# Four kinds of products of a chunked delta-rule scan write only their own columns

### What is the reference?

```python
def step(state, inp):                       # b = 8, h = 16, i = j = 16, float32
    q_t, k_t, v_t, a_t, b_t = inp
    state = a_t[..., None, None] * state
    stored = jnp.einsum('bhij,bhj->bhi', state, k_t)
    delta = b_t[..., None] * (v_t - stored)
    state = state + jnp.einsum('bhi,bhj->bhij', delta, k_t)
    o_t = jnp.einsum('bhij,bhj->bhi', state, q_t)
    return (state, o_t)
_, outs = jax.lax.scan(step, state0, (qT, kT, vT, aT, bT))     # 1024 tokens
...
out = out * jax.lax.rsqrt(var + 1e-06) * rms_w
x = x + ga * (out * jax.nn.silu(h @ Wgate) @ Wout)
...                                          # second norm, router, experts
```

### Which lines change?

Each product has its own columns only.

In the kernel before, the read and add products have a moving operand of 48 columns that is read twice, so that 96 columns are written: 48 to the unit's own place, 48 to a spare place of the bank behind the last unit. A delta product repeats its 16 columns six times and writes them from its own place onwards over the places of the units that follow, which are written again by their own products. A gram product takes the keys of its own and the two next units, 96 columns. In the kernel after, each writes 48, 48, 16 and 32 columns, its own. The weights, the order of the instructions, their number and the waits are as before.

```diff
--- before.py
+++ after.py
@@ -929,18 +929,6 @@
 
 
 
-                    def twice(h_, j):
-
-                        return rec_block[h_][:, j:HU + 1:HU - j, :]
-
-                    def repeated(ap):
-                        return bcast(ap.unsqueeze(1), [P, WIDE // (3 * C), 3 * C])
-
-                    def window(ap, u, end=None):
-                        per = ap.shape[-1]
-                        stop = u + WIDE // per
-                        return ap[:, u:stop if end is None else min(stop, end)]
-
                     def step(n, k):
                         r, kr = n - LAG_REC, slot(k, LAG_REC)
                         o, ko = n - LAG_OUT, slot(k, LAG_OUT)
@@ -961,8 +949,8 @@
                                 wait(pe, "sdiag_done", *half(r - 1, h_))
                                 for j in range(HU):
                                     u = h_ * HU + j
-                                    ins = pe.matmul(twice(h_, j), s_diag[:, u].rearrange("p g i -> p (g i)"),
-                                                    repeated(mk4[:, kr, u, GK:GQ + 1, :].rearrange("p a i -> p (a i)")),
+                                    ins = pe.matmul(rec_block[h_][:, j, :], s_diag[:, u].rearrange("p g i -> p (g i)"),
+                                                    mk4[:, kr, u, GK:GQ + 1, :].rearrange("p a i -> p (a i)"),
                                                     start=False, stop=False, skip_group_check=True)
                                 ins.then_inc(M["read_mm"], 1)
                         if act_on(c):
@@ -1001,8 +989,8 @@
                                 if h_ == 1:
                                     wait(pe, "ap_done", min(c, NCH) - 1)
                                 for u in range(h_ * HU, h_ * HU + HU):
-                                    ins = pe.matmul(window(d_units[h_], u % HU), t_diag2[:, kr % 2, u].rearrange("p g i -> p (g i)"),
-                                                    bcast(rhs[:, u:u + 1, :], [P, WIDE // C, C]), start=True, stop=True)
+                                    ins = pe.matmul(d_units[h_][:, u % HU, :], t_diag2[:, kr % 2, u].rearrange("p g i -> p (g i)"),
+                                                    rhs[:, u, :], start=True, stop=True)
                                 ins.then_inc(M["delta_mm"], 1)
                             if h_ == 0 and act_on(o):
                                 wait(pe, "osq_done", o)
@@ -1030,8 +1018,8 @@
                                 for j in range(HU):
                                     u = h_ * HU + j
                                     moving = ap4[:, kr, u].rearrange("p a i -> p (a i)")
-                                    ins = pe.matmul(twice(h_, j), d_diag[:, u].rearrange("p g i -> p (g i)"),
-                                                    repeated(moving), start=False, stop=True,
+                                    ins = pe.matmul(rec_block[h_][:, j, :], d_diag[:, u].rearrange("p g i -> p (g i)"),
+                                                    moving, start=False, stop=True,
                                                     skip_group_check=True)
                                 ins.then_inc(M["add_mm"], 1)
 
@@ -1070,8 +1058,8 @@
                             wait(pe, "ap_done", c - 1)
                             keys = mk4[:, kc_, :, KF:QF + 1, :].rearrange("p u a i -> p u (a i)")
                             for u in range(U):
-                                ins = pe.matmul(window(gram, u, U), k_diag2[:, kc_ % 2, u].rearrange("p g i -> p (g i)"),
-                                                window(keys, u, U), start=True, stop=True)
+                                ins = pe.matmul(gram[:, u, :], k_diag2[:, kc_ % 2, u].rearrange("p g i -> p (g i)"),
+                                                keys[:, u, :], start=True, stop=True)
                             ins.then_inc(M["gram_done"], 1)
                         if act_on(c):
 
```

### What did one profiled run look like?

The page is one execution under the profiler, slowest core; times in us unless marked ns, Lnnn a source line. Parts: engine busy times, 40 slices in busy tenths (PEclk is TensorE's granted clock), DMA queues, the critical chain, the costliest instruction groups (busy, mean ns, idle before and its releaser), DMA issues. The chain is left out here.

```text
span 2510.9 us, 52953 instructions
## 1 busy us (share of the span) xinstructions
PE 2270.2 (90%) x18501; PEld 2183.4 (87%) x18501; DVE 1882.2 (75%) x4934; ACT 1288.5 (51%) x3437; POOL 999.8 (40%) x1072
## 2 busy tenths in 40 slices
PE   3699999999999999999999999728999999999998
PEld 2599889898898898899898998718999999999997
DVE  2589989899999999999999998568645554554543
ACT  2445555555555555555555554225445555554543
POOL 2233343443443443443443433134444444444443
PEclk7799999999999999999999999858999999999999
DMA  1112222222222222222122221132223332333222
GB/s 58 26 37 44 41 52 46 41 52 45 42 52 41 45 51 44 44 52 44 42 52 43 44 47 40 29 108 70 39 42 77 83 75 45 77 54 65 45 43 28
DMA packets 346696, 125.57 MB, mean 50 GB/s; under 512 B 280944, under 2 KB 339776, under 8 KB 346304
## 3 DMA queue, kind: packets, MB, share of 16 engines
q1 hardware_dynamic: 321344, 88.48, 15.9%
q0 software_dynamic: 25088, 33.70, 8.3%
HBM read 54.69 MB, written 33.88 MB: 35 GB/s over the span
## 5 line engine op out<-in xcount | busy, mean ns | idle before, releaser
L1729 POOL DMA_INDIRECT out_dram<-ys,row_col x128 | 213.5, 1668 | 396.9 <-DVE ys L1429 377.4
L1033 PE MATMUL rec_banks<-ap,d_diag 128*128 128x96 f32 x2048 | 248.4, 281 | 75.9 <-DVE d_diag L760 75.9
L1033 PEld LDWEIGHTS rec_banks<-ap,d_diag 128*128 128x128 f32 x2048 | 240.0, 196 | 88.2 <-issue 88.1
L1597 PE MATMUL bank<-w_hi,act_hi 128*128 128x256 f32 x1024 | 288.3, 282 | 0.0
L1599 PE MATMUL bank<-w_hi,act_lo 128*128 128x256 f32 x1024 | 288.2, 281 | 0.0
L1598 PE MATMUL bank<-w_lo,act_hi 128*128 128x256 f32 x1024 | 288.2, 281 | 0.0
L1401 DVE TENSOR_TENSOR act_lo<-act_full,act_hi 128x512 fp32r<-128x512 f32 x256 | 174.0, 690 | 114.5 <-ACT act_hi L1529 112.5
L1073 PE MATMUL gram<-mk,k_diag 128*128 128x96 f32 (+2 forms) x2048 | 250.6, 283 | 1.2 <-DMA k_diag<-k_pair 1.2
L1073 PEld LDWEIGHTS gram<-mk,k_diag 128*128 128x128 f32 x2048 | 245.1, 200 | 3.1 <-DMA k_diag<-k_pair 3.1
L964 PE MATMUL rec_banks<-mk,s_diag 128*128 128x96 f32 x2048 | 246.5, 273 | 1.3 <-DVE s_diag L242 1.3
L964 PEld LDWEIGHTS rec_banks<-mk,s_diag 128*128 128x128 f32 x2048 | 239.0, 192 | 1.9 <-DVE s_diag L242 1.9
(11 more groups left out here) (286 smaller groups left out, 6686.9 us busy)
## 6 DMA issues: line engine op xcount, KB each, us to landing
k_diag<-k_pair SPq DMA_DIRECT2D x256, 64.0 KB, 2.3
t_diag<-t_pair SPq DMA_DIRECT2D x128, 128.0 KB, 3.5
w_raw<-in_L_ffn_w_dram SPq DMA_DIRECT2D x16, 1024.0 KB
x<-in_L_attn_x_dram SPq DMA_DIRECT2D x64, 128.0 KB
xr<-in_L_attn_x_dram SPq DMA_DIRECT2D x64, 128.0 KB
out_dram<-x SPq DMA_DIRECT2D x64, 128.0 KB
h_rows<-h SPq DMA_DIRECT2D x64, 128.0 KB
tok<-h_rows,row_col POOLq DMA_INDIRECT x128, 2.8
```

Of the source, the lines that this page charges most:

```text
L1033: ins = pe.matmul(twice(h_, j), d_diag[:, u].rearrange("p g i -> p (g i)"), repeated(moving), start=False, stop=True, skip_group_check=True)
L1597: pe.matmul(out_, w_up.bitcast(F32R), x_up.bitcast(F32R), start=start, stop=False)
L1729: pool.indirect_dma_start(out_rows, bass.IndirectOffsetOnAxis(ap=row_col[:, t, pair:pair + 1], axis=0), ys[:, q % RING, i, :], None, compu ...
```

### How long did it take before?

| | before |
|---|---|
| median of 3 runs, us | 2514.07 (2505.54 to 2516.59) |
| profiled execution, its own time, us | 2512.66 |
| its span, us | 2510.9 |
| PE busy, us (share) | 2270.2 (90%) |
| PE weight load (PEld) busy, us (share) | 2183.4 (87%) |
| DVE busy, us (share) | 1882.2 (75%) |
| ACT busy, us (share) | 1288.5 (51%) |
| POOL busy, us (share) | 999.8 (40%) |

### Faster or slower?

New time over old: 1.267, so slower.

The changed kernel took 3182.09 us (median of 4 runs, 3170.64 to 3184.22), beside 2514.52 us for the kernel before: 1.267 times as long, with a 95% interval of 1.264 to 1.269. That is 668 us more, or 10.4 us for each of the 64 chunks.

A forecast was written before the change was run, and what follows sets the result against it. The prediction took PE and DVE both to bound the scan loop, at the full 2.4 GHz clock. To the kernel before (2514.52 us) it added 415 us of lowered clock, less a little saving: 2900 us, range 2450 to 3400.

The forecast's parts named there:

- the likelier case: In the scan, thinner streams count as little work and the clock falls inside the steps; slower, chance 0.7.
- The saving at an unchanged clock: Four kinds in the scan: 13 to 18 ns off each instruction, 0 to 1.5 us a step, 0 to 95 us in all.
- The clock falls inside the steps: Scan steps: thin products drop the clock to one half; all four kinds low would cost 12.8 us a step, 820 us.
- The projections bring the clock back: Dense projections of each scan step, 128 columns, should restore the clock, so about half the low-clock cost was taken.
- Half of the cost: Four kinds in the scan: about half of 12.8 us a step taken as lost, 6.5 us, 415 us in all.
- The other side: Scan: weight loads count as work, the clock stays at 2.4 GHz, shorter products end at 2460 us; faster, chance 0.2.

### Why was the prediction right in direction and short in size?

The main cause of the 668 us: with all four kinds narrow, TensorE's clock stands at 1.2 GHz for about three quarters of the scan (mean 0.63 of full from 1000 to 1400 us, 1.00 in the kernel before), while PE is busy all the time. In every step from 400 to 1400 us the clock falls in the add products, which follow the thin delta products (add takes 5.04 to 6.65 us instead of 3.78), and is low through all read products (3.49 us for 16 instead of 1.92) up to the q, k and g projections of the next chunk. In 18 of the 29 steps it is low through the gram products in between, too (7.01 us instead of 3.74); in the other 11 it comes back before them, behind the output projection of 256 columns, and the thin gram products lose it again. With the gram products alone put back to 96 columns, the clock that has come back there stays up through gram (3.74 us) and read (1.88 us) in every step: the kernel took 2762 us, 420 less, and the loss fell from 668 to 255 us, although narrow gram products alone cost only 33 us.

The forecast was 2900 us with a range of 2450 to 3400, and slower as the likelier case; measured were 3182 us. The range reached from an unchanged clock to a clock that is low for most of the scan, so that the time lies in it says little; the mechanism is what was tested. Point by point:

- **The saving at an unchanged clock was put too high.** The prediction took 13 to 18 ns off each of 128 instructions of a step, at most 2 us (128 times 18 ns is 2.3), from four instructions of 8 columns that follow each other every 92 ns. In a long run at full clock the 16-column products follow every 106 ns (16 in 1.70 us), the 48-column ones every 107.5 ns (16 read products in 1.72 us, in the run with only the gram products put back), and the 96-column ones every 110 ns; gram products take 3.74 us with 32 columns and with 96. So 0 to 4 ns are saved on an instruction, under half a us in a step. Four instructions between others were a poor sample of a cadence. The reason given, that loading weights sets the pace, fits these figures. The Trainium skill's page "TensorE: Matmul & The Clock Gate", section "LDWEIGHTS (loading the stationary operand)", says that a weight load's time goes by the stationary operand's columns. No run here varied those; with 128 of them throughout, a sixth of the moving columns left the pace at 106 ns against 110.
- **The clock falls inside the steps.** This was the likelier case of the forecast, and it is what happened. Instructions that the change does not touch show it: a q projection took 439 ns on average instead of 285.
- **The projections bring the clock back.** Also as forecast: in every step from 400 to 1400 us the q projections begin at the low clock (8 take 2.05 us instead of 1.14), and the delta products behind the q, k and g projections run at the full one. At the end of the scan, where the q, k and g projections and the gram products are gone and of the projections only v and output stay, the clock stays at 0.50 for 96 us with PE busy for 90.73 of them.
- **Half of the cost was taken, and only on the four kinds.** This is the term that was too small: all four kinds at the low clock, 12.8 us a step, and half of that, 6.5 us and 415 us in all, where 10.4 us and 668 us were measured. On the four kinds half was close: from 400 to 1400 us PE's busy time on them grew by about 7.1 us a step (read 3.85 to 6.97, add 3.9 to 5.8, gram 3.7 to 5.9, delta 3.84 to 3.71, the time of a kind divided by its steps). No row stood behind the half, and the clock was low for about 75% of the loop; it came close because the delta products ran at the full clock and the others partly or wholly at the low one, and that is partly luck. What was left out is that the instructions in between pay too: PE's busy time in all went from 939.78 / 42 = 22.4 us to 1000 / 29 = 34.5 us a step, 12.1 us more, and the other 5 us of that lie in products that the change leaves alone. PE's wait for d_diag, 55.8 / 42 = 1.3 us a step before, is gone and gives that much back.
- **The other side, that weight loads alone keep the clock up and the kernel ends at 2460 us, did not hold.** In the loop PE's weight loads were busy for 388 of 400 us at a mean clock of 0.63. The same page of the Trainium skill, section "What's actually happening", says that the clock is set by how busy PE has been recently. Taken as busy time in the profile, this case goes against it, and the measurement decides: 100% busy gave 0.63 here, where 94% busy had given 1.00.
- **The cost is not a sum over the kinds.** Narrowing delta alone cost 147 us, gram alone 33, read and add alone 109, together 289; all at once 668. Pairs show where the sum breaks: delta with gram cost 172 us and delta with read and add 255, both near the sum of the two; gram with read and add cost 335, where the sum is 142. As long as one of gram and read stays wide, the fall ends there at the latest: with narrow delta products alone the add products behind them took 6.80 us instead of 3.78 in one step, and all gram products after them were at full speed. With both thin, the clock is low through the read products and up to the projections: in every step with all kinds narrow, in 26 of 34 with the delta products wide.

What stays open: what exactly the chip counts. All runs changed how many columns a product streams and writes, so moving columns, the words written to PSUM and the work of the array are not told apart. Whether an operand is repeated was not varied by itself either; the wide gram products have no repeated operand, and the clock rises or stays up in them all the same. Idle time was not varied by itself: with read and add alone narrow, the clock fell at the add products in 30 of the 32 steps in which PE had waited just before them and in none of the 7 others, while in the kernel before PE waits there in every step and the clock falls in 2 of 43, and in the kernel after it falls in every step without a wait.

### What carries over to other kernels?

Before moving columns are cut from products that are paced by their weight load, look at what the cut can save: here 0 to 4 ns of 110 for up to five sixths of the columns. Those columns were almost free, and they held the clock. Read the granted clock beside the busy time: here stretches of thin products were 100% busy at 0.50, and a single wide group between the place where the clock comes back and the next thin group can be worth far more than its own columns (420 us for one kind that alone cost 33).

### What did the runs show of the hardware that was not expected?

- The same thin products run at either clock, as they find it: with read and add alone narrow, all 80 stretches of 16 read instructions from 400 to 1400 us took 118 ns an instruction (length of the stretch divided by 16), behind wide gram products; in the kernel after, all 58 took 218 ns, behind thin ones.
- A fall is not certain: with only the gram products narrow, neighbouring steps ran the same 32 instructions in 4.66 us and 3.74 us, the first with a fall and the second without. The mean clock of that loop was 0.96.
- At a full clock, narrowing the gram products from 96 to 32 columns did not change their time at all: 3.74 us for 32 instructions in both.
